# Regrouping TensorE's small products in the merged stage of a one-core graph network kernel

### What is the reference?

```python
x = _layernorm(x + L0(x, adj, U))          # layer 0
x = _layernorm(x + L1(x, adj, mask, ...))  # three adjacency products, 128 wide
x = _layernorm(x + L2(x, adj, ...))        # one adjacency product
x = _layernorm(x + L3(x, adj, mask, ...))  # one adjacency product, batch norm, relu

def L0(x, W, U):
    Ws = 0.5 * (W + W.T)
    K = Ws * sigmoid(U @ U.T)
    d = rsqrt(maximum(K.sum(-1), EPS))
    return w_scale * ((K * d[:, None] * d[None, :]) @ x)
```

### What was edited?

In the merged stage both `at_product`s of a stripe stand after unit 1, and both `k_pair`s (now both of the stripe before) after unit 3. In the first graph's stage both `k_pair`s also stand together after unit 3. The arithmetic is the same.

```diff
                     for q in range(Q):
                         if i > 0 or q > 1:
                             unit(b, i, q)
-                        if q == 0 and i > 1:
-                            k_pair(n - 2, s, 1, first=(i == 2))
-                        elif q in (1, 2) and i + 2 < T:
-                            at_product(i + 2, q - 1)
-                        elif q == Q - 1 and i > 0:
-                            k_pair(n - 1, 1 - s, 0, first=(i == 1))
+                        for k in range(KP):
+                            if q == 1 and i + 2 < T:
+                                at_product(i + 2, k)
+                            elif q == Q - 1 and i > 0:
+                                k_pair(n - 1, 1 - s, k, first=(i == 1))
...
-            def two_stripes(b, jj, first=False):
-
-                n = b * T + jj * 2
-                if first:
-                    k_pair(n - 2, 0, 0, first=True)
-                for s in range(2):
-                    for q in range(Q):
-                        if not (first and s == 0 and q < 2):
+            def layer_0(b):
+                for k in range(2 * Q):
+                    unit(b, k // Q, k % Q)
+                for k in range(KP):
+                    k_pair(b * T, 0, k, first=True)
+                with pe.Fori(1, TP) as jj:
+                    for s in range(2):
+                        for q in range(Q):
                             unit(b, jj * 2 + s, q)
-                        if q == 0:
-                            k_pair(n + s - 2, s, 1, first=(first and s == 0))
-                        elif q == Q - 1:
-                            k_pair(n + s - 1, 1 - s, 0)
-
-            def layer_0(b):
-                for k in range(2 * Q + 2):
-                    unit(b, k // Q, k % Q)
-                two_stripes(b, 1, first=True)
-                with pe.Fori(2, TP) as jj:
-                    two_stripes(b, jj)
+                        for k in range(KP):
+                            k_pair(b * T + jj * 2 + s - 1, 1 - s, k)
 
             def layers_0_to_2(b, with_y=False):
                 n = b * T
-                k_pair(n + T - 2, 0, 1)
                 for q in range(KP):
                     k_pair(n + T - 1, 1, q, last=True)
```

### What did one profiled run look like?

How to read it: one execution, slowest core, us unless ns; L and a number is a source line. 1 busy time by engine, 2 the same in 40 slices (tenths; PEclk the granted TensorE clock), 3 DMA queues, 4 the chain that set the end, 5 groups by cost and what they waited for, 6 DMA issues and landing times.

```text
span 2516.0 us, 42822 instructions
## 1 busy us (share of the span) xinstructions
PE 2143.7 (85%) x12514; PEld 998.6 (40%) x12612; DVE 1310.1 (52%) x2629; ACT 945.4 (38%) x1956; POOL 607.5 (24%) x596
## 2 busy tenths in 40 slices
PE   4889889997989979998889979899799988999710
PEld 2344343452445434443334524454344433345300
DVE  6950188323972159521893139811595218932179
ACT  5830077112751047410682127510474107711001
POOL 2410044101440024200351014400242003410055
PEclk9999999998999989899899999899998999999955
DMA  8920689008950379206890089603892068900531
GB/s 216 305 86 17 255 264 284 9 34 295 307 185 26 149 255 305 95 26 237 253 287 34 17 305 304 195 21 129 275 307 98 26 246 261 295 11 34 209 142 67
DMA packets 372583, 431.57 MB, mean 172 GB/s; under 512 B 21106, under 2 KB 284276, under 8 KB 355956
## 3 DMA queue, kind: packets, MB, share of 16 engines
q1 hardware_dynamic: 369760, 420.33, 50.6%
q10 hardware_dynamic: 2708, 9.44, 1.2%
HBM read 417.11 MB, written 12.58 MB: 171 GB/s over the span
## 4 chain that ended last, share of the span: by engine, by line
PE 68%; DMA 12%; DVE 7%; issue 6%; ACT 3%; POOL 2%; SPq 1%; ACTq 0%; POOLq 0%; DVEq 0%
PE acc L476 14%; PE acc L438 9%; PE acc L439 9%; PE acc L440 9%; PE side L375 8%; PE acc L386 8%; DMA pair<-adj 6%; DMA col_ring<-adj 6%; PE acc L493 4%; PE side L428 2%; PE side L378 2%; PE side L408 1%; ACT gate L661 1%; PE side L393 1%; PE side L417 1%
## 5 line engine op out<-in xcount | busy, mean ns | idle before, releaser
L1272 POOL TENSOR_TENSOR pair<-pair,gate 128x512 f32<-128x512 f32 x256 | 326.3, 1275 | 747.4 <-DVE pair L874 719.1
L375 PE MATMUL side<-ident,col_ring 128*128 128x128 f32 x2048 | 342.3, 291 | 114.3 <-DVE at L875 33.0
L476 PE MATMUL acc<-at,xs 128*64 128x512 f16 x3072 | 401.9, 403 | 39.2 <-DVE xs L981 29.8
L874 DVE TENSOR_TENSOR pair<-row_ring,side 128x512 f32<-128x512 f32 x512 | 350.6, 685 | 81.0 <-ACT at L658 50.6
L438 PE MATMUL acc<-at,pair 128*128 128x512 f16 (+1 forms) x1024 | 388.3, 379 | 0.0
L439 PE MATMUL acc<-at,pair 128*128 128x512 f16 (+1 forms) x1024 | 388.1, 379 | 0.0
L440 PE MATMUL acc<-at,pair 128*128 128x512 f16 (+1 forms) x1024 | 388.1, 379 | 0.0
L658 ACT ACTIVATE at<-side 128x512 f32 (+1 forms) x512 | 305.9, 598 | 205.4 <-PE side L375 188.1
L375 PEld LDWEIGHTS side<-ident,col_ring 128*128 128x128 f32 x2048 | 220.3, 143 | 402.7 <-issue 191.9
L875 DVE TENSOR_TENSOR at<-side,at 128x512 f32 (+1 forms) x512 | 349.2, 682 | 0.0
L386 PE MATMUL acc<-pair,v 128*64 128x512 f32 x1024 | 283.7, 640 | 40.8 <-POOL v L1285 34.1
(11 more groups left out here) (144 smaller groups left out, 1955.7 us busy)
## 6 DMA issues: line engine op xcount, KB each, us to landing
col_ring<-adj SPq DMA_DIRECT2D x512, 256.0 KB, 4.7
row_ring<-adj SPq DMA_DIRECT2D x512, 256.0 KB, 4.6
pair<-adj SPq DMA_DIRECT2D x64, 1024.0 KB, 7.8
row_ring<-adj SPq DMA_DIRECT2D x32, 1024.0 KB, 6.4
col_ring<-adj SPq DMA_DIRECT2D x32, 1024.0 KB, 6.9
x<-x_in SPq DMA_DIRECT2D x8, 512.0 KB, 5.4
x_all<-x ACTq DMA_DIRECT2D x8, 512.0 KB, 3.4
y_all<-y ACTq DMA_DIRECT2D x8, 512.0 KB, 2.6
```

Source lines behind the costliest of these rows:

```text
L375: mm = nc.tensor.transpose(turn[:, q % 2, t * P:(t + 1) * P], col_ring[:, q, t, :], ident[:, :])
L476: mm = nc.tensor.matmul(acc[g * C:(g + 1) * C, home, :], xs[:, i, part_ * C:(part_ + 1) * C], at[:, h, i, c:c + W], start=(first and n == ...
L874: nc.vector.tensor_tensor(k, row_ring[:, q, :], turn[:, q % 2, :], ALU.add).then_inc(row_used[q], 1)
L1272: nc.gpsimd.tensor_tensor(k, k, gate[:, 0, :], ALU.mult).then_inc(k_done[q], 1)
```

### What were the times without the change?

| what | value |
|---|---|
| time, median of 3 runs | 2515.99 us (2515.06 to 2519.88) |
| profiled execution | 2517.85 us, span 2516.0 us |
| TensorE matmuls busy | 2143.7 us (85%) |
| VectorE busy | 1310.1 us (52%) |
| ScalarE busy | 945.4 us (38%) |
| merged stage, 690 to 700 us: TensorE / VectorE / ScalarE busy | 9.85 / 9.66 / 7.90 us of 10 |
| same stretch: granted clock, DMA share | 1.00, 0.98 |
| first stage, 90 to 100 us: TensorE / VectorE / ScalarE busy | 8.20 / 9.82 / 8.27 us of 10 |
| TensorE's idle time at the transposes, ended by VectorE's `at` | 33.0 us in 54 waits |

### Faster or slower?

New time over old: 1.023, so slower.

The changed kernel takes 2574.61 us (median of 4 runs, 2564.85 to 2579.67) against 2515.52 us for the kernel before (2511.7 to 2519.88): a ratio of 1.023 with a 95% interval of 1.0193 to 1.0266, 59 us slower. The profiled execution, the slowest of the four, has a span of 2577.7 us, 61.7 us more than before. The mean granted TensorE clock is 0.940 (0.943 before).

The account below looks back on a forecast made before the run. TensorE's order was taken to bound a merged stripe at 6.76 us until grouping lengthens a slot ring to 7.24 us; 112 x 0.48 = 54 us on 2516 gives 2570 us, range 2528 to 2590 us.

Parts of the forecast that it names:

- In the merged stage TensorE's order sets the pace before, and the ring has room: Merged stage: TensorE's order makes a stripe 6.76 us; the ring through unit 1's slot is 6.38 us, 0.38 us to spare.
- The ring grows by 0.86 us to 7.24 us, a stripe costs 0.48 us more: Merged stage, unit 3 to next unit 3: both K pairs inside add 1.87 - 1.01 = 0.86 us, exceeding 6.76 us.
- 112 times 0.48 us are 54 us: K pairs stand before a next stripe's unit 0 14 times in each of 8 graphs, each costing 0.48 us: 54 us.
- TensorE's own saving is worth nothing: TensorE: grouped K pairs take about 1.87 us instead of 2.02, pieces save about 0.15 us, but TensorE then waits.
- The last-layer pieces should just fit in the other slot's ring: Merged stage, pieces together after unit 1: the other slot's ring has about 0.6 us more to carry and should fit.
- The other stages and the tail stay: Outside the changed stages: the other stages and the stage's tail were claimed unchanged.
- The way to the other side, that ScalarE's row sum shifts and the ring does not bind: Merged stage: row sum and copies shift, TensorE's 0.3 us saved per stripe counts to some 0.2 us: 2499 us; faster 0.10.

### Why was the prediction right?

The terms used here: a stripe of 128 rows is worked on in units 0 to 3, each of them four transposes on TensorE, a copy on ScalarE and two steps on VectorE, the second of which (`at`) frees the slot. A K pair is one `k_pair`, a last-layer piece one `at_product`. A ring is the way from TensorE's filling of a slot through the other engines back to a later filling, and the usual stripe is the length that most stripes have in the middle of the merged stages.

The main cause: TensorE fills two PSUM slots in turn, each free again only when VectorE is through with it, and unit 3 needs the slot of unit 1. With both K pairs between unit 3 and the next stripe's unit 0, ScalarE gets unit 0 0.83 us later (TensorE's distance grew from 1.81 to 2.64 us) and unit 1 queues behind it, so that unit 1's slot comes free too late. The way round, from unit 3's transposes back to the next stripe's, is 7.20 us, more than the 6.76 us that TensorE's own order takes. With only the K pairs together and the pieces put back apart, the stripe was as long and the kernel took 2561.29 us, 47 us more than before. With both last-layer pieces in that place instead of the second K pair, and the K pairs apart, the kernel took 2602.88 us at 7.81 us a stripe; the sum of the way round had given 7.76 us.

- *In the merged stage TensorE's order sets the pace before, and the ring has room.* Right, with less room than said. Moving ScalarE's row sum out of the way in the kernel before changed nothing (2514.42 us, ratio 1.0007, usual stripe 6.76 us), while the same move in the changed kernel shortened the stripe from 7.20 to 7.11 us. The room was put at 0.38 us; with the 0.15 us from the end of VectorE's write to the transposes it was 0.23 us.
- *The ring grows by 0.86 us to 7.24 us, a stripe costs 0.48 us more.* Right in size, 7.20 us and 0.44 us, but partly by luck, for two errors cancelled. The forecast left out the 0.15 us from the end of VectorE's `at` to the transposes (686.77 to 686.92). And it kept the 1.74 us from unit 0's copy to unit 1's, as if they were ScalarE's own work, where they became 1.58 us: in the kernel before unit 1's copy waited for its transposes, which a K pair held back (693.64, copy 694.43); with that K pair gone only ScalarE's queue is left. The ring is 6.38 + 0.15 + 0.83 - 0.16 = 7.20 us.
- *112 times 0.48 us are 54 us.* Near the 59 us measured, and again not term by term. In a merged stage twelve of a graph's fourteen distances grew by 0.44 us at their usual length, and the last two, which hold no pieces, by 0.8 and 0.6 us: some 47 us for seven graphs, of 55.3. The rest lies at the ends of the stages and in stripes that a late block stretched, and was not taken apart. For the first graph's stage the forecast used the merged stage's figure, though TensorE is not full there (8.20 us of 10, VectorE 9.82): its usual stripe went from 6.50 to 7.13 us, 0.63 us more, which times 14 would be 9 us, but the whole stage grew by only 6.6 us.
- *TensorE's own saving is worth nothing.* Right: two K pairs last 1.94 us against 2 x 1.08 apart, and both pieces, 1.49 us, hold the next transposes back 1.43 us against 2 x 0.77 us apart, and TensorE waits longer than it saved.
- *The last-layer pieces should just fit in the other slot's ring.* Not contradicted for the change as it is: with them put back the usual stripe stays 7.20 us. They fit there because the K pair after unit 0 has left that ring. With the pieces together and the K pairs apart the kernel took 2538.68 us, 24 us more, in part through a ring of 6.94 us over units 0, 1 and 2.
- *The other stages and the tail stay.* Right: the stages in which the change acts grew by 61.9 us and the whole span by 61.7 us.
- *The way to the other side, that ScalarE's row sum shifts and the ring does not bind.* It did not come, and forcing it did not help: with the row sum moved the kernel took 2557.69 us. This is where the picture was too thin. The forecast drew one ring through ScalarE's queue; VectorE's queue closes another, 7.11 us long, right behind it. And with both groups kept but moved to other units, the K pairs after unit 0 and the pieces after unit 2, yet another ring of 7.37 us bound and the kernel took 2568.51 us.

What stays open: no order with a double K pair was found that keeps the time of before, so a cost of grouping apart from these rings is not excluded by a run. The evidence against it is that the stripes of the changed kernel, and of those with the row sum moved or the groups moved elsewhere, have the length of a closed way read row by row. It is weakest where that way was made shorter still, with the row sum and VectorE's degree steps both moved: the shortest stripes were 6.81 us, but their mean was 7.22 us, TensorE's transposes waited 49.4 us for blocks in place of 21.2, and the kernel took 2561.16 us. The granted clock is no rival: between 690 and 700 us it was 1.00 in both kernels.

The Trainium skill, "Perfetto Trace Analysis", section "Optimization Strategy", says that the same gap repeating on the engine that should be saturated can mean too few SBUF or PSUM buffers for the next tile. The trace agrees: 0.80 and 0.81 us of idle time at unit 3 in successive stripes, each ended by the engine that frees the slot; no run here adds a slot. The Trainium skill, "Perfetto Trace Analysis", section "Matmul Optimizations", advises that matmuls run back to back in batches for the sake of TensorE's power scaling. Grouping like with like is not that: between 690 and 700 us TensorE was busy 9.85 us of 10 before and 8.88 us after, both at a granted clock of 1.00, and the kernel became 2.3% slower.

### What carries over to other kernels?

Where an engine fills a small number of slots that others empty, add up the whole way round from one fill, through the work that frees the slots, back to the next such fill, over every engine's own queue and not only the one that looks longest, before putting a long block between two fills. Here the small filler products did best spread out, so that no gap between fills was longer than the consumers' work in hand. A distance between two instructions is an engine's own work only if nothing else held the second back: look for the row that it waited for before taking it over into a sum. If a stripe's length is the same to a hundredth of a microsecond again and again and no engine is full, look for such a ring.

### What did the runs show of the hardware?

Two products of one kind in a row save little on TensorE: two K pairs 1.94 us against 1.08 us for one, so the second costs 0.86 us. From the end of VectorE's write to the start of TensorE's waiting transposes it was 0.15 us in all the rings read (686.77 to 686.92 in the changed kernel). On VectorE, with the degree steps moved ahead of unit 0, the small degree reduction cost 0.20 us of waiting right behind the product whose sums it reads; in the changed kernel, with unit 0's work between them, it cost none.
